# One row of 32 value-product records per head group, and the step order written anew around it, in a macaron block on 8 cores

## The chip, the cores and the metric

The kernel runs as one program on all 8 cores of one Trainium2 chip. Each core computes one of the eight 128-row tiles of the output; it gets all eight tiles of the input, with its own tile first, and there is no traffic between cores. The metric is the device time of the slowest core in microseconds. Engines are named as the profile names them: PE (TensorE matmul), PEld (its weight loads), DVE (VectorE), ACT (ScalarE), POOL (GpSimd), SP (SyncE, which issues the DMAs).

## What is computed

The reference takes x of 1024 rows by 256 columns and adds three layers to it, each after a layer norm:

```python
x = x + 0.5 * ffn(layernorm(x))     # 8 experts of 96 hidden units, top 2 by router score
x = x + attention(layernorm(x))     # 16 heads of 16; q, k, v, out = (x @ basis.T) @ (amp*cos(phase)).T
x = x + 0.5 * ffn(layernorm(x))     # the same expert weights again
# ffn: hidden = silu(gate) * up for all experts, out = sum over experts of weight * hidden @ down
# attention: softmax(q @ k.T / 4) @ v over all 1024 rows
```

## The kernel before, in words

Keys and values are needed for all 1024 rows, so every core runs the first feed-forward layer and the key and value projections on all eight tiles, in two blocks of four tiles (512 rows); queries, the output projection and the last feed-forward layer are for its own tile alone. Products in float32 are split into a high and a low part (hi by ACT, lo by DVE or POOL as the difference) and made of three passes.

All work is cut into steps, and one hand-written list, `stages`, sets the order. Each engine walks the whole list and issues the instructions that are its own part of a step; between engines there are only semaphores. So the list fixes the order on each engine, and a step early on one engine may be waited for by another much later. The steps that matter here:

- G and U (L877): gate and up products of one sixth of the hidden units for a block, six matmul passes of 512 columns each. ACT takes silu of G (L572), DVE multiplies with U out of PSUM (L765), POOL weighs with the route (WEIGH, L446), ACT makes the high part (HI, L500), DVE the low part (LO, L700). DOWN (L990) multiplies with the down weights, 24 + 12 matmuls per tile, and waits for LO piece by piece. G and U use two banks in turn, so U number q waits until DVE has read U number q-2. `feat` has five buffers, so silu of G number n waits for LO number n-5.
- ROUTE and TOP (L929, L953, and DVE from L667): router scores and the top 2 of a block; SPREAD (L896) turns the weights.
- KEY, KEY_REST, QUERY, VALUE (L1021, L1029, L1040): keys and queries are cut into three bfloat16 parts, which SP stacks by DMA (L396, L403) for the score products.
- MAX i (L1071), i from 0 to 31, a head of one key block: one matmul of 512 columns, from which DVE reads the largest score of each query (L795, `neg_max`). Two banks in turn: MAX i waits for the reading of MAX i-2.
- PARTS g (DVE, L802 to L804) after the four MAX of head group g (eight groups), and TURN_MAX g (L1080, four matmuls with two stationary columns), which ACT copies (L588) into the rows of the queries that subtract the maximum.
- SCORES i (L1093): four matmuls of 128 columns, one for each key tile, with the keys stationary; ACT takes the exponential (L595) into `probs` (in the tensor `many`). Two banks in turn: SCORES i waits for the exponential of SCORES i-2. SCORES of group g wait for the copy of TURN_MAX g.
- PV (L1111): values times probabilities. Before, one step PV g,kt is one key tile of a head group: four matmuls, one for each head, in which 32 columns are stationary and each writes its own 32 partitions of one bank. Each float32 matmul is two records in the trace, so a step is 8 records, and there are 32 such steps. The first step of a group waits for the exponentials of its four heads.
- PV_OUT g (ACT, L598) copies a group's sums, TURN_PV g (L896) turns them, and DVE adds them up (L823, L826 to L830). AT, X and Y (L896, L1046, L1056) make the output projection.
- The last layer: GU2 (L1125, L1139), UP2 and GATE2 (DVE, L840 and L846), HID2 (POOL L481, DVE L852), HT (L896), DOWN2 (L1159).
- WARM (L908): matmuls of the identity whose result nobody reads.

## Time and profile before

| | |
|---|---|
| median of 3 runs | 142.23 us (142.16 to 143.59) |
| the profiled execution | 142.51 us, of which the span of the slowest core is 140.7 us |
| spans of the eight cores | 138.0 to 140.7 us |
| instructions | 2800 |

The span runs from the first to the last instruction of a core; the time also holds what lies around it, 1.8 us here. Times of the trace are counted from the start of a core's span. A row "x2" or "x4" is that many instructions in a row, with the time from the start of the first to the end of the last; matmuls overlap in the pipeline, so the pitch from start to start is shorter than what one lasts.

### The profile page before, as it was taken

The numbers are of one execution on the slowest core, as the hardware profiler recorded it, in microseconds if no ns is written. First come the engines' busy times: TensorE is split into PE (matmuls) and PEld (weight loads), VectorE is DVE, ScalarE is ACT, GpSimd is POOL, SyncE is SP. The second block draws the span as 40 slices with busy tenths as digits, with TensorE's granted clock in tenths as the row PEclk, the third lists the DMA queues.
The fourth block names the chain that finished last, engine by engine and source line by source line (L and its number), as shares of the span: only waits on it lengthen the run. The fifth ranks groups of instructions, "written<-read, shape, count | busy, mean of one in ns | idle before, by whom it ended". The sixth has DMA issues, their size and how long they took to land.

```text
span 140.7 us, 2800 instructions; the slowest of 8 cores (138.0 to 140.7 us)
## 1 busy us (share of the span) xinstructions
PE 128.7 (91%) x1038; PEld 100.2 (71%) x1038; DVE 98.5 (70%) x257; ACT 73.5 (52%) x145; POOL 47.3 (34%) x56
## 2 busy tenths in 40 slices
PE   5988899996799999999999998969999999989992
PEld 5977587884479999888798965546556655558981
DVE  0233999789897747747696498999888865354771
ACT  4007647571445033644857037698877888822340
POOL 4024989839963218673257020000000000001030
PEclk9999999999779999999999999999999999999999
DMA  3899910000500000000025750007710000000001
GB/s 82 66 265 406 326 73 0 0 2 0 129 20 5 0 0 2 9 2 5 0 62 155 204 146 1 5 7 210 196 41 0 5 0 5 0 5 0 0 0 40
DMA packets 7029, 8.70 MB, mean 62 GB/s; under 512 B 936, under 2 KB 5224, under 8 KB 7016
## 3 DMA queue, kind: packets, MB, share of 16 engines
q1 hardware_dynamic: 7016, 8.53, 21.9%
q8 instruction: 8, 0.13, 0.4%
q14 instruction: 5, 0.04, 0.1%
HBM read 4.27 MB, written 0.13 MB: 31 GB/s over the span
## 4 chain that ended last, share of the span: by engine, by line
PE 62%; DVE 15%; DMA 7%; ACT 5%; issue 5%; POOL 2%; SPq 2%; POOLq 1%; DVEq 0%
PE bank L877 19%; PE bank L990 10%; DMA x<-x_in 7%; PE bank L1111 7%; PE bank L1093 6%; PE bank L1071 5%; PE bank L896 3%; DVE feat L765 2%; PE bank L929 2%; PE bank L1159 2%; DVE xt_lo L716 2%; ACT many L595 1%; PE bank L908 1%; ACT qs L588 1%; PE bank L1139 1%
## 5 line engine op out<-in xcount | busy, mean ns | idle before, releaser
L795 DVE TENSOR_REDUCE neg_max<-bank 128x1 f32<-128x512 f32 x32 | 20.9, 685 | 3.3 <-PE bank L1071 3.1
L460 POOL TENSOR_TENSOR rstd<-var_eps,minus_half 128x4 f32<-128x4 f32 (+1 forms) x5 | 4.7, 945 | 49.7 <-DVE var_eps L642 44.5
L446 POOL TENSOR_TENSOR feat<-feat,route_w 128x512 f32<-128x512 f32 x12 | 17.8, 1498 | 10.3 <-DVE feat L765 5.8
L595 ACT ACTIVATE many<-bank 128x512 f32<-128x512 f32 x32 | 18.4, 598 | 3.3 <-PE bank L1093 1.6
L990 PE MATMUL bank<-down_hi,big 128*128 128x256 f32 x96 | 18.5, 284 | 0.2 <-DVE big L700 0.2
L908 PE MATMUL bank<-ident 128*128 128x128 f32 x100 | 15.4, 310 | 2.1 <-POOL minus_half L431 1.5
L908 PEld LDWEIGHTS bank<-ident 128*128 128x128 f32 x100 | 14.6, 225 | 2.4 <-POOL minus_half L431 1.5
L572 ACT ACTIVATE feat<-bank 128x512 f32<-128x512 f32 x12 | 7.2, 600 | 17.4 <-PE bank L877 14.3
L990 PEld LDWEIGHTS bank<-down_hi,big 128*128 128x128 f32 x96 | 15.2, 188 | 0.6 <-DVE big L700 0.4
L990 PE MATMUL bank<-down_lo,big 128*128 128x256 f32 x48 | 13.4, 278 | 0.0
L1111 PE MATMUL bank<-many,v_mem 128*32 128x128 f32 x256 | 12.8, 283 | 0.2 <-ACT many L595 0.2
L628 DVE BATCH_NORM_STATS2 stats<-x 128x6 f32<-128x256 f32 x16 | 6.3, 419 | 9.2 <-DMA x<-x_in 9.1
L1093 PE MATMUL bank<-qs,big 98*128 98x128 bf16 x128 | 12.2, 220 | 0.1
L700 DVE TENSOR_TENSOR big<-feat,big 128x512 fp32r<-128x512 f32 x12 | 11.5, 976 | 1.1 <-ACT big L500 1.0
L1071 PE MATMUL bank<-big,qs 96*128 96x512 bf16 x32 | 11.5, 385 | 0.3 <-DVE neg_max L795 0.2
L1093 PEld LDWEIGHTS bank<-qs,big 98*128 98x128 bf16 x128 | 8.2, 97 | 5.0 <-issue 3.3
L765 DVE TENSOR_TENSOR feat<-feat,bank 128x512 f32<-128x512 f32 x12 | 8.1, 682 | 4.8 <-PE bank L877 2.7
L500 ACT CAST big<-feat 128x512 fp32r<-128x512 f32 x12 | 7.3, 621 | 5.9 <-POOL feat L446 5.9
L877 PE MATMUL bank<-xt_hi,up_hi 128*128 128x512 f32 x24 | 7.6, 399 | 2.3 <-DVE feat L765 2.3
L990 PEld LDWEIGHTS bank<-down_lo,big 128*128 128x128 f32 x48 | 9.0, 188 | 0.1
L716 DVE TENSOR_TENSOR xt_lo<-bank,xt_hi 128x512 fp32r<-128x512 f32 (+2 forms) x11 | 6.2, 589 | 4.0 <-ACT xt_hi L518 4.0
L877 PE MATMUL bank<-xt_hi,gate_hi 128*128 128x512 f32 x24 | 8.4, 432 | 0.7 <-POOL gate_lo L466 0.7
(190 smaller groups left out, 268.8 us busy)
## 6 DMA issues: line engine op xcount, KB each, us to landing
big<-k_cut SPq DMA_DIRECT2D x24, 128.0 KB
many<-w_gate_in SPq DMA_DIRECT2D x3, 256.0 KB, 8.6
many<-w_up_in SPq DMA_DIRECT2D x3, 256.0 KB, 8.8
many<-w_down_in SPq DMA_DIRECT2D x1, 768.0 KB, 10.1
x<-x_in SPq DMA_DIRECT2D x2, 256.0 KB, 5.0
x<-x_in SPq DMA_DIRECT2D x1, 512.0 KB, 10.1
many<-v_mem SPq DMA_DIRECT2D x4, 128.0 KB, 2.3
qs<-q_cut SPq DMA_DIRECT2D x6, 64.0 KB, 2.0
```

The source lines that it names most:

```text
L446: pool.tensor_tensor(feat[:, n % NH, :], feat[:, n % NH, :], route_w[:, g % 2, :], ALU.mult).then_inc(weighed_s, 1)
L595: act.activation(probs[:, n % PROBS, :], scores_b[n % 2], ACT.Exp, scale=SCALE).then_inc(scores_read, 1)
L700: dve.tensor_tensor(hid[:, g % 2, 1, m, :], feat[:, n % NH, :], hid[:, g % 2, 0, m, :].bitcast(F32), ALU.subtract).then_inc(hid_lo_s, 1)
L716: dve.tensor_tensor(lo, seen_as(t_b[n], hi), hi.bitcast(F32), ALU.subtract).then_inc(t_free[t_bank[n]], 1)
L765: dve.tensor_tensor(feat[:, n % NH, :], feat[:, n % NH, :], ffn_banks(m)[1], ALU.mult).then_inc(gated_s, 1)
L795: dve.tensor_reduce(neg_max[:, n // GH, n % GH, :], max_b[n % 2], AX_X, ALU.max, negate=True).then_inc(max_read, 1)
L877: ins = pe.matmul(dst, stationary[a](dh), moving[b](dh), start=(c == 0), stop=(c == len(order) - 1))
L908: pe.matmul(banks8[st[2]][:, 0:P], ident[:, :], ident[:, :], start=True, stop=True)
L990: ins = pe.matmul(down_b[tile % 2][:, 0:D], hid[:, g, a, m, i * P:(i + 1) * P], (down_hi, down_lo)[b][:, m, :], start=(m == 0 and k == 0), ...
L1071: pe.matmul(max_b[i % 2], qs[0:PART_ROWS, h // HALF, h % HALF, :], ks[b][0:PART_ROWS, h, :], start=True, stop=True).then_inc(max_full, 1)
L1093: ins = pe.matmul(scores_b[i % 2][:, kt * P:(kt + 1) * P], ks[b][:, h, kt * P:(kt + 1) * P], qs[:, h // HALF, h % HALF, :], start=True, st ...
L1111: ins = pe.matmul(pv_b[g % 2][32 * j:32 * j + 32, 0:P], v1[:, b * BT + kt, hg * GH + j, :], probs[:, (GH * g + j) % PROBS, kt * P:(kt + 1) ...
```

## The change

Two edits. The step PV g,kt becomes PV g, which issues the sixteen matmuls (32 records) of a head group's four key tiles in a row behind one wait. And the list `stages` is written anew throughout; it holds the same steps otherwise, and the waits of the other steps are as they were. The core of the diff:

```diff
@@ the list
-              ("VALUE", 2), ("MAX", 11), ("PARTS", 2), ("SCORES", 4), ("OUT_W",), ("PV", 0, 0), ("KEY_REST", 1, 1),
-              ("MAX", 12), ("SCORES", 5), ("PV", 0, 1), ("SCORES", 6), ("MAX", 13), ("TURN_MAX", 2), ("PV", 0, 2),
...
+              ("SCORES", 3), ("PARTS", 2), ("SCORES", 4), ("VALUE", 2), ("OUT_W",), ("SCORES", 5), ("MAX", 12),
+              ("PV_OUT", 0), ("MAX", 13), ("PV", 0), ("TURN_MAX", 2), ("SCORES", 6), ("MAX", 14), ("SCORES", 7),
...
@@ the tensor engine's part of the step
-                    _, g, kt = st
+                    g = st[1]
                     b, hg = g // HG, g % HG
-                    if kt == 0:
-                        pe.wait_ge(scores_read, GH * (g + 1))
...
-                    for j in range(GH):
-                        ins = pe.matmul(pv_b[g % 2][32 * j:32 * j + 32, 0:P], v1[:, b * BT + kt, hg * GH + j, :],
-                                        probs[:, (GH * g + j) % PROBS, kt * P:(kt + 1) * P],
-                                        start=(kt == 0), stop=(kt == BT - 1))
-                    if kt == BT - 1:
-                        ins.then_inc(pv_s, 1)
+                    pe.wait_ge(scores_read, GH * (g + 1))
...
+                    for kt in range(BT):
+                        for j in range(GH):
+                            ins = pe.matmul(pv_b[g % 2][32 * j:32 * j + 32, 0:P], v1[:, b * BT + kt, hg * GH + j, :],
+                                            probs[:, (GH * g + j) % PROBS, kt * P:(kt + 1) * P],
+                                            start=(kt == 0), stop=(kt == BT - 1))
+                    ins.then_inc(pv_s, 1)
```

**The attention on PE.** In the kernel before, a stretch of head groups 4 and 5. L1111 is PV (x4 is one step of one key tile), L1093 SCORES, L1071 MAX, L896 here TURN_PV.

```order
L1111 MATMUL bank4<-many,v_mem 32x128 x4
L1093 MATMUL bank3<-qs,big 128x128 x4
L1111 MATMUL bank4<-many,v_mem 32x128 x4
L1071 MATMUL bank0<-big,qs 128x512
L1093 MATMUL bank2<-qs,big 128x128 x4
L1111 MATMUL bank4<-many,v_mem 32x128 x4
L1071 MATMUL bank1<-big,qs 128x512
L896 MATMUL bank7<-ident,feat 128x128
L1111 MATMUL bank5<-many,v_mem 32x128 x4
```

In the kernel after, PE from PV 0 on: L1108 is PV, L1077 TURN_MAX, L1090 SCORES (here 6, 7 and 8), L1068 MAX.

```order
L1108 MATMUL bank4<-many,v_mem 32x128 x16
L1077 MATMUL bank6<-ident_bf,neg_cut 2x128 x4
L1090 MATMUL bank2<-qs,big 128x128 x4
L1068 MATMUL bank0<-big,qs 128x512
L1090 MATMUL bank3<-qs,big 128x128 x4
L1090 MATMUL bank2<-qs,big 128x128 x4
L1068 MATMUL bank1<-big,qs 128x512
```

The four pieces of a group stand together now, and the SCORES and MAX that lay between them follow in a row, some of them two of a kind in a row.

**The end of the first block's gate and up products on PE.** Before, from SPREAD 0 (L896) on: G 0,5, then U 0,4 and U 0,5, and only then ROUTE 1 (L929).

```order
L896 MATMUL bank<-ident,spread 128x128 x4
L877 MATMUL bank<-xt_hi,gate_hi 128x512 x2
L877 MATMUL bank<-xt_hi,gate_lo 128x512 x2
L877 MATMUL bank<-xt_lo,gate_hi 128x512 x2
L877 MATMUL bank<-xt_hi,up_hi 128x512 x2
L877 MATMUL bank<-xt_hi,up_lo 128x512 x2
L877 MATMUL bank<-xt_lo,up_hi 128x512 x2
L877 MATMUL bank<-xt_hi,up_hi 128x512 x2
L877 MATMUL bank<-xt_hi,up_lo 128x512 x2
L877 MATMUL bank<-xt_lo,up_hi 128x512 x2
L929 MATMUL bank<-xt_hi,router 16x512 x2
L929 MATMUL bank<-xt_lo,router 16x512 x2
```

After, from the same step (L893) on: G 0,4, then ROUTE 1 (L926), G 0,5 and U 0,5.

```order
L893 MATMUL bank<-ident,spread 128x128 x4
L874 MATMUL bank<-xt_hi,gate_hi 128x512 x2
L874 MATMUL bank<-xt_hi,gate_lo 128x512 x2
L874 MATMUL bank<-xt_lo,gate_hi 128x512 x2
L926 MATMUL bank<-xt_hi,router 16x512 x2
L926 MATMUL bank<-xt_lo,router 16x512 x2
L874 MATMUL bank<-xt_hi,gate_hi 128x512 x2
L874 MATMUL bank<-xt_hi,gate_lo 128x512 x2
L874 MATMUL bank<-xt_lo,gate_hi 128x512 x2
L874 MATMUL bank<-xt_hi,up_hi 128x512 x2
L874 MATMUL bank<-xt_hi,up_lo 128x512 x2
L874 MATMUL bank<-xt_lo,up_hi 128x512 x2
```

ROUTE 1 moved from behind U 0,5 to ahead of it; the same products stand on either side otherwise.

## Rows read from the trace of the kernel before

**Rows 1.** The page, its span, then busy time (share of the span) and instructions.
```profile
span 140.7 us, 2800 instructions; the slowest of 8 cores (138.0 to 140.7 us)
PE 128.7 (91%) x1038; PEld 100.2 (71%) x1038; DVE 98.5 (70%) x257; ACT 73.5 (52%) x145; POOL 47.3 (34%) x56
```

**Rows 2.** The page, its chain of waits by engine.
```profile
PE 62%; DVE 15%; DMA 7%; ACT 5%; issue 5%; POOL 2%; SPq 2%; POOLq 1%; DVEq 0%
```

**Rows 3.** Spans and granted clock of two cores.
```profile
core 3: 139.5 us, clock 1.000
core 5: 140.7 us, clock 0.988
```

**Rows 4.** Stretches of core 5: length, then busy time of PE, PEld, DVE, ACT, POOL; clock.
```profile
84.00:96.00 12.00, 9.83 (x68) 6.34 (x67) 11.00 (x23) 9.16 (x17) 0.00 (x0) 1.00 0.08 22
96.00:124.00 28.00, 27.68 (x424) 16.23 (x423) 20.61 (x57) 22.01 (x45) 0.00 (x0) 1.00 0.18 50
```

**Rows 5.** PE in order of time, core 5: start, length, line, count.
```profile
107.30 0.64 PE L1111 MATMUL bank<-many,v_mem 128*32 128x128 f32 x16
107.88 0.33 PE L896 MATMUL bank<-ident,feat 128*128 128x128 f32 x1
108.14 0.43 PE L1111 MATMUL bank<-many,v_mem 128*32 128x128 f32 x8
108.50 0.40 PE L1093 MATMUL bank<-qs,big 98*128 98x128 bf16 x4
108.73 0.38 PE L1071 MATMUL bank<-big,qs 96*128 96x512 bf16 x1
108.95 0.39 PE L1093 MATMUL bank<-qs,big 98*128 98x128 bf16 x4
109.27 0.43 PE L1111 MATMUL bank<-many,v_mem 128*32 128x128 f32 x8
...
113.61 0.39 PE L1080 MATMUL bank<-ident_bf,neg_cut 128*2 128x128 bf16 x4
113.93 0.39 PE L1071 MATMUL bank<-big,qs 96*128 96x512 bf16 x1
```

**Rows 6.** The page, its costliest groups: the readers of MAX and of SCORES.
```profile
L795 DVE TENSOR_REDUCE neg_max<-bank 128x1 f32<-128x512 f32 x32 | 20.9, 685 | 3.3 <-PE bank L1071 3.1
L595 ACT ACTIVATE many<-bank 128x512 f32<-128x512 f32 x32 | 18.4, 598 | 3.3 <-PE bank L1093 1.6
```

**Rows 7.** DVE in order of time, core 5, in the attention.
```profile
104.69 0.16 DVE L802 TENSOR_TENSOR neg_max<-neg_max 128x4 f32<-128x4 f32 x1
...
105.17 1.28 DVE L795 TENSOR_REDUCE neg_max<-bank 128x1 f32<-128x512 f32 x2
```

**Rows 8.** ACT in order of time, core 5, in the attention.
```profile
118.73 0.57 ACT L588 CAST qs<-bank 2x512 bf16<-2x512 f32 x1
...
124.20 0.27 ACT L598 COPY feat<-bank 128x128 f32<-128x128 f32 x1 [1.40 <-PE bank L1111]
```

**Rows 9.** PE, core 5, from U 0,5 to DOWN 0,0,0.
```profile
36.11 0.70 PE L877 MATMUL bank<-xt_hi,up_hi 128*128 128x512 f32 x2 [2.27 <-DVE feat L765]
...
42.80 0.28 PE L990 MATMUL bank<-down_hi,big 128*128 128x256 f32 x1
```

**Rows 10.** PE and DVE, core 3, the same place.
```profile
36.06 0.70 PE L877 MATMUL bank<-xt_hi,up_hi 128*128 128x512 f32 x2 [2.23 <-DVE feat L765]
...
38.40 3.88 DVE L700 TENSOR_TENSOR big<-feat,big 128x512 fp32r<-128x512 f32 x3
...
41.21 0.28 PE L990 MATMUL bank<-down_hi,big 128*128 128x256 f32 x1
```

**Rows 11.** PE, core 5, where DOWN 1,0,1 starts.
```profile
75.10 0.39 PE L990 MATMUL bank<-down_hi,big 128*128 128x256 f32 x1 [0.21 <-DVE big L700]
```

**Rows 12.** DVE and POOL, core 5, in the last layer.
```profile
132.55 0.42 DVE L840 TENSOR_TENSOR route_w<-bank,chosen 128x256 f32<-128x256 f32 x1 [0.44 <-PE bank L1139]
...
133.45 1.43 POOL L481 TENSOR_TENSOR feat<-feat,route_w 128x256 f32<-128x256 f32 x2 [4.88 <-DVE feat L846]
```

More of the change, by code:

```diff
@@ L1096, in _ @@
                 elif kind == "PV":
-                    _, g, kt = st
+                    g = st[1]
                     b, hg = g // HG, g % HG
-                    if kt == 0:
-                        pe.wait_ge(scores_read, GH * (g + 1))
-                        if hg == 0:
-                            for i in (2 * b, 2 * b + 1):
-                                freed(pe, t_no[("VALUE", i, 0)])
-                        if g < 2:
-                            pe.wait_ge(x_s, TILES - 1 + g)
-                        else:
-                            pe.wait_ge(pv_read, g - 1)
-                    for j in range(GH):
-                        ins = pe.matmul(pv_b[g % 2][32 * j:32 * j + 32, 0:P], v1[:, b * BT + kt, hg * GH + j, :],
-                                        probs[:, (GH * g + j) % PROBS, kt * P:(kt + 1) * P],
-                                        start=(kt == 0), stop=(kt == BT - 1))
-                    if kt == BT - 1:
-                        ins.then_inc(pv_s, 1)
+                    pe.wait_ge(scores_read, GH * (g + 1))
+                    if hg == 0:
+                        for i in (2 * b, 2 * b + 1):
+                            freed(pe, t_no[("VALUE", i, 0)])
+                    if g < 2:
+                        pe.wait_ge(x_s, TILES - 1 + g)
+                    else:
+                        pe.wait_ge(pv_read, g - 1)
+                    for kt in range(BT):
[4 more added lines that the diff above has]
+                    ins.then_inc(pv_s, 1)
                 elif kind == "TURN_PV":
```

76 lines of the change are left out of this document (38 added, 38 removed), and 11 rows, old and new, of the table stages.

## The prediction, written before the changed kernel ran

> **What bounds the kernel now.** I read the page first, then the chain of waits, the spans of the cores, the busy times by stretch, and last PE, DVE and ACT in order of time where the change touches them. The page gives PE 91% of the span and DVE 70% [rows 1], and the chain that ended last is PE for 62% and DVE for 15% [rows 2]: PE sets the end over most of the kernel, with stretches where another engine does. The attention shows both cases [rows 4]. From 84 to 96 us PE works 9.83 of 12 us and DVE 11.00: DVE, which reads the maxima, sets the pace. From 96 to 124 us PE works 27.68 of 28 us, DVE 20.61 and ACT 22.01: PE sets the pace, and it is there that the value products lie. The reader should see in these two rows how near the others are: if PE gave up 7 us of the 28, ACT would be the bound even without a single wait.
>
> **What the new form of PV removes.** The price is in the order of time on PE [rows 5]. SCORES to MAX is 0.23 us from start to start (108.50 to 108.73) and MAX to SCORES 0.22, but SCORES to PV is 0.32 (108.95 to 109.27): going in costs 0.10. One step of 8 records holds PE for 0.36 (108.14 to 108.50), two in a row for 0.58 (107.30 to 107.88). So a further step costs 0.22, and a run of n steps 0.14 + 0.22n. Going in and out together is 0.24 for each run, however long. TURN_MAX, with two stationary columns, behaves the same way: alone it holds PE 0.32 (113.61 to 113.93), so a TURN_MAX next to a PV shares its run. Counted on PE from the first PV on, the kernel before has 28 such runs (27 with a PV, one of TURN_MAX alone), the kernel after 13 (8 with a PV, 5 of TURN_MAX alone). 15 runs at 0.24 us are 3.6 us of PE time. If the in and out are not a matter of the form of the matmul but of each accumulation starting anew, nothing is saved by grouping; the two steps in a row of one group (0.22 for the second) speak against that.
>
> The Trainium skill ("TensorEngine Tiling (Array Packing)", Key Properties) says that a change of tiling mode drains TensorE while a change of tile alone does not. The 0.24 us for each run above are what such a drain looks like here. The same page (PSUM Bottleneck) warns that faster matmuls only move the bound to the engines that empty the banks; that is the second rival below, and its price is worked out there from rows.
>
> **What the coarser order gives back.** A PV of 32 records holds PE for 0.14 + 4 x 0.22 = 1.02 us, 1.12 with the way in. Behind it DVE has at most two banks of MAX to read and ACT two of SCORES. One reading lasts 0.69 us and one exponential 0.60 [rows 6], two readings back to back 1.28 [rows 7]: a full pair covers the 1.12, a single one does not. I walked two stretches with the pitches above; a bank can be read 0.39 us after its matmul's start.
> - From PV 2 to PV 3 PE has 1.02 (PV 2) + 4 x 0.23 (SCORES) + 4 x 0.22 (MAX) + 0.32 and 0.10 (TURN_MAX 5) + 0.10 = 3.34 us. DVE has in the same time four readings at a pitch of 0.60, and PARTS, 0.48 (104.69 to 105.17 [rows 7]), so 2.9 to 3.1; ACT four exponentials, PV_OUT 0.27 and the TURN_MAX copy 0.57 [rows 8], 3.1 to 3.3. No wait of PE longer than 0.1 comes out, but the three engines are level to within a tenth.
> - From PV 0 to PV 2 there are waits. ACT's list has SCORES 5, PV_OUT 0, TURN_MAX 2, SCORES 6, so behind PV 0 it takes the copy of 0.27 and that of 0.57 before the exponential of SCORES 6; PE issues SCORES 6, MAX 14, SCORES 7, SCORES 8, and SCORES 8 needs that exponential: it waits 0.8 us. Where two SCORES stand in a row again (11 and 12, 13 and 14) the second waits for an exponential of 0.60 that has just begun: 0.5 and 0.3 us. MAX 19 waits 0.2 for a reading that KEY_REST 1,1 has pushed back on DVE.
> - Behind TURN_MAX 7 the pairs 24, 25 and 26, 27 meet ACT again: 0.4 us.
>
> That is 2.2 to 2.4 us given back of the 3.6. I take 1.2 us for the attention. Its bounds: 3.6 if no wait arises (PE stays the bound, [rows 4]), and a loss if each block starves DVE (third rival).
>
> **What else the new list moves.** Three places bear on the path, the rest lies under an engine that is busy anyway.
> - U 0,5 waits 2.27 us for DVE's reading of U 0,3, until 36.11 us [rows 9]. DVE is in a long row of work there, and its order up to that reading is the same but for one statistics instruction, so the reading comes at the same time. After, ROUTE 1 runs ahead of that wait and not behind it. On core 3 the 22 matmuls of 512 columns from U 0,5 to DOWN take 5.15 us (36.06 to 41.21 [rows 10]), 0.23 each, so ROUTE 1 with four is 0.9. On core 5 the same 22 take 6.69 (36.11 to 42.80 [rows 9]), 1.5 more, and its granted clock over the run is 0.988 against 1.000 [rows 3]: behind the gap it ran for a while at the lower of the two levels. So 0.9 us of work leaves the place behind the gap, and up to 1.5 more goes if the clock holds with a gap of only 1.3 us. But a second limit lies close: DOWN needs the fourth LO. On core 3 that ends at 42.28 (38.40 + 3.88 [rows 10]), just when PE comes to it, 1.07 us into DOWN. After, DVE has U 0,4, LO 0 to 2, U 0,5, LO 3 in a row; they are the same instructions without two short pauses, and I get LO 3 some 0.2 to 0.3 us earlier. So an undisturbed core gains 0.2 to 0.3 us, core 5 up to 1.8. As the time is that of the slowest core, and core 5 lies 1.2 us behind core 3 [rows 3], the slowest core gains 1.4 either way. If the clock falls again, core 5 still gains about 0.9; if the new order of the LO costs DVE one of them (1.3 us) more ahead of DOWN, nothing is left.
> - DOWN 1,0,1 waits 0.21 us for the last LO [rows 11]; after, one idle matmul (WARM) ahead of the last U's has moved behind them. I take 0.2 for wait and matmul together, 0 to 0.4.
> - In the last layer DVE does GATE2 0 before UP2 0. UP2 0 waits 0.44 us for its products [rows 12]; GATE2 0 fits into that wait, so POOL's first HID2, at 133.45, can start some 0.4 earlier, and of that 0.2 to 0.3 reaches the last matmul. I take 0.3.
> - At the start the change is worth nothing: ACT rounds the first gate weights before it normalises and not after, in a pause of its own, and DVE then goes through the same row of work. If those weights land late, the normalising waits behind the rounding; a cast of the same width is near the copy of 0.57 us [rows 8], so 0 to 0.6, and I take 0. KEY_REST 0,0 moves behind two more DOWN tiles on DVE, and SP stacks the keys from it; but MAX 0 and 1, which read them, are not taken by DVE before the third layer norm is done. That norm is the cover; without it the wait would be one DMA, which I leave inside the range.
>
> The sum: 142.51 (the profiled execution) - 1.2 - 1.4 - 0.2 - 0.3 = 139.4 us. The profiled execution is 0.3 above the median of the runs, 142.23, and part of the 1.4 is core 5's lag, which other executions may hold in another size. I leave it at 139.4, 2.0% under the median.
>
> **The rivals.**
> - *PE stays the bound and nothing is given back.* For it: 27.68 of 28 us busy, and DVE and ACT have 6 to 7 us of slack [rows 4]. Against it: the pairs of SCORES, and a slack that is spread unevenly. Then the whole 3.6 comes, 142.51 - 3.6 - 1.9 = 137.0.
> - *The bound goes over to the readers at once, so the attention gains nothing.* DVE is at 11.00 of 12 us up to 96 us already [rows 4], and KEY_REST 1,1 moves into the stretch behind. Of the 3.6 us all comes back as waits for exponentials and readings, and only the other places gain, or half of them: 142.51 less 1 to 1.9, about 141.
> - *The blocks starve the readers, and it is slower.* If only one MAX and one SCORES is waiting when a PV block begins, DVE runs dry: 1.12 us of block, 0.22 to the next MAX and 0.39 until it can be read, less 0.69, is 1.0 us; seven blocks give 7 us against 3.6 saved, so 142.5 + 3.4 - 1.9 = 144.0. It decides from half of the blocks on. Against it: ahead of six of the eight PV a MAX or two lie close by, and the walk from PV 2 to PV 3 shows no dry reader.
>
> **How the numbers follow.** My forecast (attention 0.5 to 2.3) gets 0.56, the full gain 0.16, no gain in the attention 0.20, slower by starving 0.08. A measurement of this kernel can tell about 1% from no change, 1.4 us. The forecast case is faster by over 1% nine times in ten, the full gain always, the no-gain case in a third (0.50 + 0.16 + 0.07); so faster 0.73, same 0.20, slower 0.07. The range goes from the full gain to just above the no-gain case: 137.0 to 141.4.
>
> **What would show it.** Right: between the first PV and the last, 13 changes into the 32-column form and no more, PV of 32 records at 1.0 to 1.1 us; PE's busy share between 96 us and the end of the attention falls from 99% to about 93%, with waits on PE for ACT L592 behind PV 0 (0.8 us) and at the SCORES pairs; U 0,5 waiting about 1.3 us, and DOWN 0,0,0 or its fourth piece waiting on DVE. Wrong: PE without waits there (first rival), DVE or ACT above 95% (second), or idle time of DVE of about 1 us behind most PV (third); a lowered clock at another place; or a row of 32 records that takes clearly more than 1.02 us, in which case the cost was in the step and not in the change of form.

## The result and the profile after

The kernel after takes 138.54 us (median of 4 runs, 137.57 to 139.38); the kernel before, timed beside it, 142.77. The ratio is 0.970, 95% interval 0.960 to 0.980. The forecast was 139.4, its range 137.0 to 141.4. The sum was close. Its terms were not: the attention and the last layer gave less than predicted, the first feed-forward layer more, and in part for a reason that the prediction did not have. In some executions the cores of one die lag at a lower granted clock; the ratios below leave those executions out, the medians hold them. The profiled execution of the kernel after took 139.38 us, 3.1 less than the 142.51 from which the prediction counted; the medians of the two kernels differ by 4.2.

The page, answering to [rows 1] and [rows 2]:

```profile
span 137.6 us, 2800 instructions; the slowest of 8 cores (133.5 to 137.6 us)
PE 124.4 (90%) x1038; PEld 101.4 (74%) x1038; DVE 96.5 (70%) x257; ACT 73.6 (53%) x145; POOL 47.7 (35%) x56
...
PE 62%; issue 11%; POOL 8%; DVE 8%; ACT 7%; POOLq 0%; DVEq 0%; ACTq 0%
```

PE works 4.3 us less than the 128.7 of before with the same 1038 matmuls, while the span is 3.1 shorter. POOL is now in the chain with 8% where it had 2%, and DVE has 8% instead of 15%: a first sign that something changed between these two.

**Where the 3.1 us went.** I cut each core's time at four instructions that both kernels have: POOL's first WEIGH, DVE's first reading of a MAX, the statistics of the last layer norm, and the last addition into x. On core 1 of the kernel after, the slowest, in order of time on POOL and DVE:

```profile
31.78 1.29 POOL L443 TENSOR_TENSOR feat<-feat,route_w 128x512 f32<-128x512 f32 x1 [1.00 <-ACT route_w L562]
```

```profile
80.16 1.88 DVE L792 TENSOR_REDUCE neg_max<-bank 128x1 f32<-128x512 f32 x3
...
124.12 0.43 DVE L632 BATCH_NORM_STATS2 stats<-bank 128x6 f32<-128x256 f32 x1 [0.48 <-PE bank L1053]
...
135.00 0.42 DVE L853 TENSOR_TENSOR x<-x,bank 128x256 f32<-128x256 f32 x1 [0.82 <-PE bank L1155]
```

The same four on core 5 of the kernel before, its slowest, stand at 31.84, 82.39, 127.11 and 138.12. Both cores come to the first WEIGH at the same time. From there to the first MAX it is 48.38 us instead of 50.55 (-2.2), from there to the statistics 43.96 instead of 44.72 (-0.8), from there to the end 10.88 instead of 11.01 (-0.1). The table below has these three stretches for every kernel that ran. The other cores agree within 0.1 us in the last two. In the first, cores whose granted clock stayed up lie apart from those where it fell for some microseconds, so it has two columns. The stretch ahead of the first WEIGH differs by 1.6 to 3.2 us between the cores of one run; the first turning of x already starts anywhere from 10.5 to 13.1 us in the kernel before. A clock that falls ahead of the first WEIGH lengthens that stretch and is in neither column.

| kernel | median us (runs) | ratio to before | WEIGH to MAX, clock up | same, clock fell | MAX to statistics | to the end |
|---|---|---|---|---|---|---|
| before | 142.2 to 142.8 (3 to 19) | 1 | 49.1 to 49.5 | 50.1 to 50.6 | 44.7 | 11.0 |
| after | 138.54 (4) | 0.970 [0.960, 0.980] | 46.5 to 46.8 | 48.2 to 48.4 | 43.9 to 44.0 | 10.9 |
| early_new | 140.00 (4) | 0.981 [0.977, 0.984] | 46.5 to 46.8 | 48.2 to 48.4 | 44.7 | 11.0 |
| attn_new | 141.84 (10) | 0.993 [0.989, 0.997] | 49.1 to 49.4 | 50.7 to 50.9 | 43.9 | 10.9 |
| pv_pieces | 149.26 (4) | 1.047 [1.043, 1.050] | 46.6 | 48.1 to 48.4 | 50.7, or 53.7 to 54.0 | 10.9 |
| g04_behind_xt1 | 142.75 (10) | 1.004 [0.999, 1.008] | 49.4 to 49.5 | 50.7 to 50.8 | 44.7 | 11.0 |
| route1_ahead | 142.42 (10) | 0.999 [0.993, 1.004] | 49.4 to 49.6 | 50.8 | 44.7 | 11.0 |
| down_cast_early | 143.27 (10) | 1.007 [1.003, 1.011] | 48.5 to 48.8 | 50.1 to 50.4 | 44.7 | 11.0 |
| cast_early_down_late | 141.40 (11) | 0.993 [0.990, 0.997] | 47.4 to 47.6 | none | 44.7 | 11.0 |
| idle_matmuls_in_wait | 137.75 (4) | 0.969 [0.966, 0.973] | 46.5 to 46.8 | none | 43.9 | 10.9 |
| down0_behind_g11 | 136.71 (4) | 0.960 [0.955, 0.966] | 45.7 to 45.9 | none | 43.9 | 10.9 |
| attn_reordered | 138.26 (6) | 0.968 [0.961, 0.975] | 46.5 to 46.6 | 48.2 to 48.4 | 43.4 | 10.9 |
| both_reordered | 136.27 (4) | 0.962 [0.954, 0.969] | 45.5 to 45.9 | none | 43.4 | 10.9 |
| pv7_ahead_of_at0 | 136.02 (4) | 0.956 [0.952, 0.959] | 45.6 to 45.8 | none | 43.3 | 10.9 |

The expectations count the attention from the first MAX to the first Y matmul, which is 43.6 us before and 42.5 after; the last layer norm's statistics come 1.1 us behind that matmul before and 1.3 after.

The first of the three stretches falls into two parts at DVE's fourth addition into x, the last of the first block (L773 before, L770 after). From the first WEIGH to it the slowest cores take 22.5 us instead of 23.8 (-1.35), cores whose clock stayed up 20.7 to 20.9 instead of 22.4 to 22.7 (-1.9). From it to the first MAX all eight cores take 25.9 instead of 26.6 to 26.8 (-0.8).

**The attention.** Stretches of core 1, answering to [rows 4], and PE in order of time behind PV 0, around PV 2 to PV 3 and at AT 0:

```profile
84.00:96.00 12.00, 10.77 (x104) 7.13 (x102) 10.92 (x21) 9.38 (x18) 0.00 (x0) 1.00 0.20 57
96.00:120.00 24.00, 21.42 (x348) 14.91 (x346) 18.16 (x49) 20.26 (x42) 0.00 (x0) 1.00 0.14 40
```

```profile
97.56 0.38 PE L1090 MATMUL bank<-qs,big 98*128 98x128 bf16 x4 [0.62 <-ACT many L592]
...
102.42 0.38 PE L1090 MATMUL bank<-qs,big 98*128 98x128 bf16 x4 [0.65 <-ACT many L592]
...
103.59 0.38 PE L1090 MATMUL bank<-qs,big 98*128 98x128 bf16 x4 [0.29 <-ACT many L592]
...
105.29 1.08 PE L1108 MATMUL bank<-many,v_mem 128*32 128x128 f32 x32
106.31 0.40 PE L1090 MATMUL bank<-qs,big 98*128 98x128 bf16 x4
...
108.62 1.08 PE L1108 MATMUL bank<-many,v_mem 128*32 128x128 f32 x32
...
119.64 0.33 PE L893 MATMUL bank<-ident,xn 128*128 128x128 f32 x1 [0.79 <-DVE xn L827]
```

PE works 21.42 of 24 us (89%) where it worked 27.68 of 28 (99%), and ACT, at 20.26, is close behind it. PV 2 holds PE from 105.29 to 106.31, the 1.02 us that was worked out, and PV 3 starts at 108.62, 3.33 after PV 2 (worked out: 3.34). Most waits are where the walk had them: 0.62 (0.8) behind PV 0, 0.65 (0.5) at SCORES 12, 0.29 (0.3) at SCORES 14, 0.23 (0.4) in two pieces behind TURN_MAX 7. The one of 0.2 at MAX 19 does not come, and one that the walk did not have does: AT 0 waits 0.79 us for DVE.

PE's work from the first PV to the first Y matmul, idle matmuls left out, falls from 28.63 to 24.60 us. Of these 4.03, 0.67 is SCORES 5, MAX 12 and MAX 13, which now stand ahead of PV 0 (pitches of 0.23, 0.22 and 0.22). That leaves some 3.4 us for the 15 runs, 0.22 each. The gaps in that work grow from 0.84 to 3.32 us, by 2.5, of which an idle matmul of two records fills 0.4.

**The first feed-forward layer.** U 0,5 does not wait at all; on no core has PE any wait there. The next wait of PE is inside DOWN 0,0,0, and behind it the clock falls on cores 1, 2, 4 and 6. Core 1, PE:

```profile
40.58 0.39 PE L987 MATMUL bank<-down_hi,big 128*128 128x256 f32 x1 [0.73 <-DVE big L697]
...
42.12 1.09 PE L874 MATMUL bank<-xt_hi,gate_hi 128*128 128x512 f32 x2
```

and by microsecond (the column behind POOL's is the granted clock; 0.50 of full speed is the level of 1.2 GHz):

```profile
41.00:42.00 1.00, 1.00 (x10) 0.87 (x8) 1.00 (x2) 0.31 (x1) 0.66 (x1) 1.00 0.06 16
42.00:43.00 1.00, 1.00 (x5) 0.79 (x4) 0.86 (x3) 0.31 (x1) 0.00 (x0) 0.65 0.00 0
43.00:44.00 1.00, 1.00 (x4) 0.81 (x3) 0.97 (x13) 0.00 (x0) 0.00 (x0) 0.50 0.00 0
```

Where most of the wait at U 0,5 went is seen on DVE and POOL. HOLO is the step of three DVE instructions that make the weights of the attention's projections; down_lo, POOL's part of SPLIT down, is the low part of a piece of the down weights. Core 3 of the kernel before, whose clock stayed up: the three HOLO instructions ahead of the reading of U 0,3, then POOL beside them.

```profile
30.82 1.40 DVE L789 TENSOR_TENSOR v_mem<-v_mem 128x512 f32<-128x512 f32 x1
32.25 1.40 DVE L790 TENSOR_SCALAR v_mem<-v_mem 128x512 f32<-128x512 f32 x1
33.68 1.64 DVE L791 TENSOR_TENSOR v_mem<-v_mem 128x512 f32<-128x512 f32 x1
35.24 0.68 DVE L765 TENSOR_TENSOR feat<-feat,bank 128x512 f32<-128x512 f32 x1
```

```profile
30.39 1.28 POOL L466 TENSOR_TENSOR down_lo<-many,down_hi 128x512 fp32r<-128x512 f32 x1 [2.21 <-ACT down_hi L512]
31.84 4.60 POOL L446 TENSOR_TENSOR feat<-feat,route_w 128x512 f32<-128x512 f32 x3 [0.18 <-ACT route_w L565]
```

The same core of the kernel after:

```profile
29.68 0.67 DVE L786 TENSOR_TENSOR v_mem<-v_mem 128x512 f32<-128x512 f32 x1
30.39 0.43 DVE L787 TENSOR_SCALAR v_mem<-v_mem 128x512 f32<-128x512 f32 x1
30.85 1.69 DVE L788 TENSOR_TENSOR v_mem<-v_mem 128x512 f32<-128x512 f32 x1
32.47 1.27 DVE L762 TENSOR_TENSOR feat<-feat,bank 128x512 f32<-128x512 f32 x2
```

```profile
28.23 1.47 POOL L463 TENSOR_TENSOR down_lo<-many,down_hi 128x512 fp32r<-128x512 f32 x1
30.70 4.80 POOL L443 TENSOR_TENSOR feat<-feat,route_w 128x512 f32<-128x512 f32 x3 [0.99 <-ACT route_w L562]
```

Two of three identical DVE instructions last 0.67 and 0.43 us instead of 1.40 and 1.40. POOL's down_lo is over when they begin, and the first WEIGH has hardly started. From the start of HOLO to the reading of U 0,3 it is 2.79 us instead of 4.42.

Three cores of the kernel before (2, 4 and 7) already have the short HOLO, as down_lo is over in time there. They pay elsewhere: SPREAD 0 waits 0.9 us for DVE, U 0,5 still waits 0.6, DOWN 0,0,0 waits 1.0, and behind that the clock falls. So the short HOLO is a part of the gain and not the whole of it.

### The profile page after: what moved, and what is told of

The parts are those of the page before. It is cut to its first block, busy times and chain, and to the rows that moved or that the text cites. A ratio compares the mean times of both kernels' runs of the same rounds, so it can differ in the third digit from the quotient of the medians.

```text
span 137.6 us, 2800 instructions; the slowest of 8 cores (133.5 to 137.6 us)
## 1 busy us (share of the span) xinstructions
PE 124.4 (90%) x1038; PEld 101.4 (74%) x1038; DVE 96.5 (70%) x257; ACT 73.6 (53%) x145; POOL 47.7 (35%) x56
## 3 DMA queue, kind: packets, MB, share of 16 engines
q1 hardware_dynamic: 7016, 8.53, 22.7%
## 4 chain that ended last, share of the span: by engine, by line
PE 62%; issue 11%; POOL 8%; DVE 8%; ACT 7%; POOLq 0%; DVEq 0%; ACTq 0%
PE bank L874 19%; PE bank L987 10%; PE bank L1108 6%; POOL feat L443 6%; PE bank L1090 5%; PE bank L893 4%; PE bank L1068 4%; PE bank L1135 3%; ACT many L592 2%; PE bank L905 2%; PE bank L1155 2%; PE bank L950 1%; DVE big L697 1%; ACT qs L585 1%; PE bank L1077 1%
## 5 line engine op out<-in xcount | busy, mean ns | idle before, releaser
L443 POOL TENSOR_TENSOR feat<-feat,route_w 128x512 f32<-128x512 f32 x12 | 18.5, 1557 | 7.3 <-ACT route_w L562 6.4
L592 ACT ACTIVATE many<-bank 128x512 f32<-128x512 f32 x32 | 17.8, 597 | 3.2 <-PE bank L1090 2.7
L905 PE MATMUL bank<-ident 128*128 128x128 f32 x100 | 14.1, 299 | 3.2 <-DMA x<-x_in 1.6
L987 PEld LDWEIGHTS bank<-down_hi,big 128*128 128x128 f32 x96 | 15.7, 193 | 1.6 <-DVE big L697 1.3
L905 PEld LDWEIGHTS bank<-ident 128*128 128x128 f32 x100 | 13.3, 213 | 3.6 <-DMA x<-x_in 1.8
L1090 PE MATMUL bank<-qs,big 98*128 98x128 bf16 x128 | 11.8, 219 | 1.8 <-ACT many L592 1.6
L1090 PEld LDWEIGHTS bank<-qs,big 98*128 98x128 bf16 x128 | 8.2, 97 | 5.8 <-issue 2.1
L1068 PE MATMUL bank<-big,qs 96*128 96x512 bf16 x32 | 11.3, 384 | 0.8 <-DVE neg_max L792 0.8
L1108 PE MATMUL bank<-many,v_mem 128*32 128x128 f32 x256 | 8.6, 276 | 0.0
L874 PE MATMUL bank<-xt_hi,gate_lo 128*128 128x512 f32 x24 | 7.9, 411 | 0.0
```

What stands on the lines that cost most here:

```text
L443: pool.tensor_tensor(feat[:, n % NH, :], feat[:, n % NH, :], route_w[:, g % 2, :], ALU.mult).then_inc(weighed_s, 1)
L592: act.activation(probs[:, n % PROBS, :], scores_b[n % 2], ACT.Exp, scale=SCALE).then_inc(scores_read, 1)
L874: ins = pe.matmul(dst, stationary[a](dh), moving[b](dh), start=(c == 0), stop=(c == len(order) - 1))
L905: pe.matmul(banks8[st[2]][:, 0:P], ident[:, :], ident[:, :], start=True, stop=True)
L987: ins = pe.matmul(down_b[tile % 2][:, 0:D], hid[:, g, a, m, i * P:(i + 1) * P], (down_hi, down_lo)[b][:, m, :], start=(m == 0 and k == 0), ...
L1068: pe.matmul(max_b[i % 2], qs[0:PART_ROWS, h // HALF, h % HALF, :], ks[b][0:PART_ROWS, h, :], start=True, stop=True).then_inc(max_full, 1)
```

## The experiments

All expectations were on record before their runs. Line numbers in a kernel differ by a line or so from those of its parent.

### The two halves of the new list

early_new has the new order up to the third layer norm and the old one behind it, with the old PV steps; attn_new is its counterpart.

```diff
@@ early_new, against before
-    stages = [("SPLIT", "router", 0), ("STATS", 0, 0), ("STATS", 0, 1), ("WARM", 15, 7), ("STATS", 0, 2), ("LN", 0),
+    stages = [("SPLIT", "router", 0), ("STATS", 0, 0), ("STATS", 0, 1), ("STATS", 0, 2), ("LN", 0),
...
-              ("STATS", 3, 2), ("DOWN", 1, 3, 1), ("WARM", 3, 2),
+              ("STATS", 3, 2), ("DOWN", 1, 3, 1),
               ("LN", 3), ("VALUE", 0), ("MAX", 0), ("MAX", 1), ("VALUE", 1),
@@ attn_new, against after
-    stages = [("SPLIT", "router", 0), ("STATS", 0, 0), ("STATS", 0, 1), ("STATS", 0, 2), ("LN", 0),
+    stages = [("SPLIT", "router", 0), ("STATS", 0, 0), ("STATS", 0, 1), ("WARM", 15, 7), ("STATS", 0, 2), ("LN", 0),
...
-              ("STATS", 3, 2), ("DOWN", 1, 3, 1),
+              ("STATS", 3, 2), ("DOWN", 1, 3, 1), ("WARM", 3, 2),
               ("LN", 3), ("MAX", 0), ("MAX", 1), ("VALUE", 0),
```

> The new order up to the third layer norm, the old order and the four-step PV behind it. Theory 1 (most of the gain lies ahead of the attention): from POOL's first weighing to DVE's first reading of a maximum a core takes 46.5 to 46.8 us (48.2 to 48.4 where the clock falls) instead of 49.2 to 50.5, the attention still 43.6, and the time is 2.5 to 3.3 us below before. Theory 2 (as predicted, 1.6 us from the early part): 1.6 us below. Theory 3 (the gain is PV's): within 0.5 us of before.

> The old order up to the third layer norm, the new order with 32 records of PV in a row behind it. Theory 1: the attention takes 42.5 to 42.7 us instead of 43.6, the time is 0.8 to 1.1 us below before. Theory 3 (all of the 3.6 us of the form changes comes): 3 us below or more. Theory of no gain: within 0.3.

The halves add: 0.981 x 0.993 = 0.974 against 0.970 for the whole. The stretches came out as the first theories had them; the times lie at the low end for early_new (2.5 us) and just under for attn_new (0.7). The long runs of records and their order are worth 0.8 us in the attention, and the last layer 0.14. The larger part is the new order of the first layer. In early_new HOLO lasts 0.67, 0.43 and 1.69 us on core 0, as in the kernel after.

The order is not all that differs there: three WARM steps (10 of the 1038 records) stand behind QUERY_REST and among the last DOWN of the kernel before, and the kernel after has them in the attention. In the second block, from the fourth to the eighth addition into x on core 3, PE is idle for 0.35 of 25.3 us before and for 0.18 of 24.45 in early_new, which has six records of idle matmuls less in it. So PE's own work sets that part, and it became shorter. How much of the 0.8 is the idle matmuls and how much their place and the order, no run tells apart.

### The value products in pieces again

pv_pieces has the kernel after's list, but PV 0 to 6 in four pieces with the SCORES and MAX that follow between them, 29 runs in the 32-column form instead of 13.

```diff
-              ("PV_OUT", 0), ("MAX", 13), ("PV", 0), ("TURN_MAX", 2), ("SCORES", 6), ("MAX", 14), ("SCORES", 7),
+              ("PV_OUT", 0), ("MAX", 13), ("PV", 0, 0), ("TURN_MAX", 2), ("PV", 0, 1), ("SCORES", 6), ("PV", 0, 2),
+              ("MAX", 14), ("PV", 0, 3), ("SCORES", 7),
```

> The new order throughout, but each PV except the last is issued in four pieces of 8 records among the steps that follow it, so that PE goes 29 times into the 32-column form instead of 13. If each run costs 0.24 us and the waits for exponentials behind a block (1.6 us in the changed kernel) go: 16 x 0.24 - 1.6 = 2.2 us more in the attention than the changed kernel, 44.7 to 45.1 us. If the waits stay: 3.8 more. If grouping itself is worth nothing and only the order counts: the attention within 0.5 us of 42.6.

The direction is right, the size far over what was expected: 50.7 us instead of 43.9 for the stretch on the three cores whose clock stayed up. From the first PV to the first Y matmul PE's busy time goes from 24.99 to 29.32 us, +4.3, which is 0.27 for each of 16 runs (0.24 was the price read before). Its idle time goes from 2.9 to 5.4, +2.5. This part is the fault of the edit: ACT's list keeps PV_OUT 0 ahead of the exponential of SCORES 6, and it now waits until the last piece is done. ACT and then PE, core 0:

```profile
94.83 0.27 ACT L597 COPY feat<-bank 128x128 f32<-128x128 f32 x1 [1.92 <-PE bank L1110]
```

```profile
96.47 0.38 PE L1092 MATMUL bank<-qs,big 98*128 98x128 bf16 x4 [1.37 <-ACT many L594]
```

On the five other cores the clock fell at 118 to 121 us, for 10 us, and the stretch took 53.7 to 54.0. So the direction of the price is shown and its size is 0.22 (after against before) to 0.27 (here); what the run shows besides is the cost of pieces in a list made for blocks.

### Is it only where G 0,4 stands, or ROUTE 1?

g04_behind_xt1 is the kernel before with G 0,4 behind XT 1 (HOLO then begins one G earlier). route1_ahead is the kernel before with ROUTE 1 ahead of U 0,5, the move to which the prediction gave most of its 1.4 us.

```diff
@@ g04_behind_xt1
-              ("G", 0, 3), ("G", 0, 4), ("XT", 1), ("HOLO",),
+              ("G", 0, 3), ("XT", 1), ("G", 0, 4), ("HOLO",),
@@ route1_ahead
-              ("HI", 1), ("U", 0, 4), ("U", 0, 5), ("LO", 1), ("WEIGH", 2), ("WEIGH", 3), ("WEIGH", 4), ("HI", 2), ("ROUTE", 1),
+              ("HI", 1), ("U", 0, 4), ("ROUTE", 1), ("U", 0, 5), ("LO", 1), ("WEIGH", 2), ("WEIGH", 3), ("WEIGH", 4), ("HI", 2),
```

> The kernel before with one step moved: G 0,4 behind XT 1. Theory 1 (DVE's three instructions on the weights of the projections ran long beside POOL, and come clear of it when the turning of block 1 is one G earlier): the first two last 0.7 and 0.4 us on all cores instead of 1.4 each on five, the reading of U 0,3 comes 1.3 to 1.8 us earlier on those, PE's wait ahead of U 0,5 falls from 2.3 to under 1 us, and the time falls by 0.5 to 2 us. Rival (the earlier reading came from the statistics step or the order of the weight splits): those lengths stay and the time is within 0.4 us of before.

> The kernel before with one step moved: ROUTE 1 ahead of U 0,5. It tests the term as the prediction put it. Theory 1 (the gain at U 0,5 came from DVE, and ROUTE 1 alone does little): U 0,5 waits 1.3 us instead of 2.2 and still until 36.1; PE then waits for LO 3 inside DOWN 0,0,0 about as much as it saved, so undisturbed cores gain 0 to 0.3 us; cores whose clock fell gain up to 1.5 if it holds; time -0.2 to -1.0. Theory 2 (ROUTE 1 in the wait is the whole early gain): from WEIGH to DOWN 0.9 us less on every core and the time 1.5 us or more down.

g04_behind_xt1 missed: it does nothing. XT 1 on ACT comes earlier, and so does the cast behind it that releases POOL's down_lo, which still runs beside HOLO (1.7, 1.4 and 1.6 us). My reason, that an earlier turning is enough, fell; what sets the kernel after apart is that POOL is done with down_lo first. route1_ahead went as its first theory had it:

```profile
35.87 0.70 PE L876 MATMUL bank<-xt_hi,up_hi 128*128 128x512 f32 x2 [1.39 <-DVE feat L764]
...
41.53 0.39 PE L989 MATMUL bank<-down_hi,big 128*128 128x256 f32 x1 [0.60 <-DVE big L699]
```

The wait at U 0,5 shrinks by 0.9 us on PE, another of 0.60 us appears at LO 3, the stretch is not shorter, and cores 0 and 1 still show a fallen clock. The time was expected 0.2 to 1.0 us lower and is the same: the move by itself is worth nothing that these runs show (0.999, interval 0.993 to 1.004). What it is worth beside a short HOLO was not run.

### DVE beside POOL

down_cast_early is the kernel before with one step moved, so that down_lo runs in a pause of POOL.

```diff
-              ... ("U", 0, 2), ("TOP", 0), ("G", 0, 3), ("G", 0, 4), ("XT", 1), ("HOLO",), ("U", 0, 3), ("LO", 0), ("SPLIT", "down", 2),
+              ... ("U", 0, 2), ("TOP", 0), ("SPLIT", "down", 2), ("G", 0, 3), ("G", 0, 4), ("XT", 1), ("HOLO",), ("U", 0, 3), ("LO", 0),
```

> The kernel before with one step moved: the split of the third down piece (SPLIT down 2) stands right behind TOP 0 and not behind LO 0, so that POOL's down_lo runs in the pause behind POOL's 'second' (from about 28.2 us) and not beside DVE's HOLO (30.8 to 35.2 us). Theory 1 (DVE's long instructions are long because POOL works beside them; this is where the early part of the changed kernel gained what I had not predicted): the first two HOLO instructions fall from 1.4 and 1.4 to 0.68 and 0.43 us on every core, the reading of U 0,3 comes 1.6 to 1.8 us earlier, U 0,5 waits under 0.8 us instead of 2.2, and from POOL's first WEIGH to the first DOWN it is 6.9 to 8.2 us instead of 9.4 (cores without a fall of the clock); the kernel is 0.9 to 2.0 us faster. Theory 2 (HOLO is long for another reason, such as what its data depend on): HOLO keeps 1.4/1.4/1.64, the time is within 0.4 us.

DVE on core 0, then PE:

```profile
29.85 0.68 DVE L788 TENSOR_TENSOR v_mem<-v_mem 128x512 f32<-128x512 f32 x1
30.57 0.43 DVE L789 TENSOR_SCALAR v_mem<-v_mem 128x512 f32<-128x512 f32 x1
31.03 1.68 DVE L790 TENSOR_TENSOR v_mem<-v_mem 128x512 f32<-128x512 f32 x1
...
35.80 4.96 DVE L699 TENSOR_TENSOR big<-feat,big 128x512 fp32r<-128x512 f32 x3
```

```profile
33.46 0.70 PE L876 MATMUL bank<-xt_hi,up_hi 128*128 128x512 f32 x2 [0.60 <-DVE feat L764]
...
40.81 0.39 PE L989 MATMUL bank<-down_hi,big 128*128 128x256 f32 x1 [1.02 <-DVE big L699]
```

The mechanism came out as stated (HOLO 0.68, 0.43, 1.68; U 0,5 waits 0.60 instead of 2.2; first WEIGH to first DOWN 7.7 us), the time did not: 143.27, 0.7% slower than before. Of the 1.7 us won up to DOWN 0,0,0, 1.0 comes back right there as a wait for LO 3: the three LO behind each other, each beside a WEIGH, last 4.96 us, 1.65 each. In the kernel after three LO in a row take 4.08. How an LO falls against POOL's instructions moves it by some tenths of a microsecond.

The rest of the gain is lost ahead of the first WEIGH, where the table does not look. POOL's down_lo now begins just ahead of another DVE instruction, one of TOP 0 on 4 columns. Core 6, DVE, POOL and PE:

```profile
26.51 1.17 DVE L688 TENSOR_SCALAR prob<-second 128x4 f32<-128x4 f32 x1 [0.77 <-POOL second L472]
```

```profile
26.37 1.27 POOL L465 TENSOR_TENSOR down_lo<-many,down_hi 128x512 fp32r<-128x512 f32 x1
```

```profile
29.49 0.63 PE L895 MATMUL bank<-ident,spread 128*128 128x128 f32 x4 [0.84 <-DVE xt_lo L715]
```

That instruction lasts 1.17 to 1.18 us on all eight cores and 0.17 on all eight of the kernel before. The route's weights come later by it, and SPREAD 0 waits 0.7 to 0.9 us. From the first G to the first WEIGH no core takes less than 18.0 us, where the kernel before needs 17.2 to 17.5 on four of its cores. From the first G to the first MAX the cores whose clock stayed up take 66.6 to 67.6 us, and 66.4 to 66.8 before: the gain of 0.6 behind WEIGH and the loss ahead of it cancel. The move took the collision from one DVE instruction to another.

A count over three kernels (before, after, down_cast_early; 8 cores each) of DVE instructions of 128x512 bears this out. LO, whose two inputs both lie in SBUF, lasts 0.68 us with POOL idle (37 of them, median) and 1.18 (up to 1.78) where POOL is busy for over 60% of it (144). The product of U, which reads one input from a bank of PSUM, lasts 0.69 (60) and 0.68 (180), the reading of a MAX 0.68 in both cases. So it is not POOL's activity as such, but who reads from SBUF. The Trainium skill ("SBUF — State Buffer", SBUF: two separate sides) says that VectorE and GpSimd share one pair of SBUF ports under an exclusive lock, held for a whole instruction; a VectorE instruction takes part in it when it runs in a two-port mode, or when it has two SBUF inputs and the GpSimd instruction reads SBUF. The trace agrees: the first HOLO instruction begins at 30.82, down_lo ends at 31.67, and HOLO ends at 32.22, 0.55 us later, about its length of 0.67 without POOL; and the instruction of TOP 0 above ends at 27.68, where down_lo ends at 27.64. I had looked at DVE's list alone and not at POOL's beside it.

cast_early_down_late adds to that kernel the move that puts work into PE's wait; G 1,1, which stood further back in this list, comes forward with it.

```diff
+              ... ("TOP", 0), ("SPLIT", "down", 2),
...
-              ("U", 1, 0), ("WEIGH", 5), ("LO", 4), ("DOWN", 0, 0, 0), ("SPLIT", "holo", 0), ("LO", 5), ("HI", 5), ("TOP", 1),
+              ("U", 1, 0), ("WEIGH", 5), ("LO", 4), ("SPLIT", "holo", 0), ("LO", 5), ("HI", 5), ("TOP", 1), ("G", 1, 1), ("DOWN", 0, 0, 0),
```

> The kernel before with the split of the third down piece right behind TOP 0, as in the run down_cast_early, and besides DOWN 0,0,0 behind TOP 1 and G 1,1. Theory 1 (the early split did shorten the path to LO 3, and what it won was lost again because PE stood for 1.0 us inside DOWN 0,0,0 and its clock fell): with work in that place W0-to-first-MAX is 46.9 to 47.6 us on all cores instead of 48.5 to 48.8 (50.1 to 50.4 with the clock down), and the kernel is 1.5 to 3 us faster than before. Theory 2 (DVE and POOL bound the whole stretch, so PE's wait moves to the next LO): 48.4 us or more, time within 0.8 us of before.

The stretch is 47.4 to 47.6 us on all eight cores, as the first theory had it: 1.7 less than before, and 2.8 less than with a fallen clock. Only 0.7% arrives in the time (expected: 1.5 to 3 us). The same DVE instruction of TOP 0 lasts 1.17 to 1.18 us here too, and from the first G to the first WEIGH it is 18.0 us at least, so 0.5 to 0.8 of the 1.7 is lost there.

### The wait for LO 3, and the clock behind it

idle_matmuls_in_wait puts three idle matmuls ahead of DOWN 0,0,0 in the kernel after; down0_behind_g11 puts DOWN 0,0,0 behind TOP 1 and G 1,1 there.

```diff
@@ idle_matmuls_in_wait
-              ("LO", 3), ("WEIGH", 5), ("U", 1, 0), ("LO", 4), ("DOWN", 0, 0, 0), ("HI", 4), ("HI", 5), ("LO", 5),
+              ("LO", 3), ("WEIGH", 5), ("U", 1, 0), ("LO", 4), ("WARM", 3, 4), ("DOWN", 0, 0, 0), ("HI", 4), ("HI", 5), ("LO", 5),
@@ down0_behind_g11
-              ("LO", 4), ("DOWN", 0, 0, 0), ("HI", 4), ("HI", 5), ("LO", 5), ("TOP", 1), ("G", 1, 1), ("DOWN", 0, 1, 0),
+              ("LO", 4), ("HI", 4), ("HI", 5), ("LO", 5), ("TOP", 1), ("G", 1, 1), ("DOWN", 0, 0, 0), ("DOWN", 0, 1, 0),
```

> The kernel after with three idle matmuls (WARM, about 0.7 us) put ahead of DOWN 0,0,0 and nothing moved: they take the place of the wait for LO 3 without bringing any work forward. It parts the wait itself from the fall of the clock behind it. Theory 1 (the clock falls because PE stood still for 0.7 us): no core's clock falls there, and from POOL's first WEIGH to DVE's first MAX it is 46.5 to 46.8 us on all eight cores instead of 48.2 to 48.4 on some; the time is 1.0 to 1.8 us under that of the kernel after. Theory 2 (the clock falls for another reason in that stretch, and moving DOWN in the run before only happened to avoid it): some cores still show 48.2 or more, time within 0.4 us of the kernel after (138.5).

> The kernel after with one step moved: DOWN 0,0,0 stands behind TOP 1 and G 1,1 on PE, so that 2 us of work lie ahead of its wait for LO 3 (0.7 us). Theory 1 (this wait is on the path, and the fall of the clock in the 10 us behind it hangs on it): the wait goes, W-to-last-DOWN is 0.6 to 0.7 us shorter on every core, and the 1.7 us that cores 1, 2, 4 and 6 lose at the lower clock go too: the slowest core gains 0.7 (clock falls elsewhere) to 2.4 us. Theory 2 (DVE and POOL set the pace of the stretch, and PE's wait only moves to a later piece): within 0.4 us.

PE on core 4 of idle_matmuls_in_wait, and stretches of its core 1:

```profile
38.07 0.83 PE L904 MATMUL bank<-ident 128*128 128x128 f32 x6
38.65 0.36 PE L986 MATMUL bank<-down_hi,big 128*128 128x256 f32 x1
```

```profile
40.00:42.00 2.00, 1.95 (x15) 1.59 (x14) 2.00 (x3) 0.94 (x2) 1.47 (x1) 1.00 0.04 8
42.00:44.00 2.00, 2.00 (x12) 1.74 (x12) 1.80 (x16) 0.50 (x2) 0.00 (x0) 1.00 0.00 0
```

The idle matmuls bring nothing forward: cores whose clock had stayed up have the same 46.5 to 46.8 us as in the kernel after. But now all eight do, and the granted clock stays at 1.00 where it was 0.50 to 0.65. So with a standstill of 0.7 us in that place the clock fell behind it on four of eight cores of the profiled run, for 3.4 us each, which cost 1.7; with six records of idle matmuls in it the clock stayed up. In the time this is not shown: the median is 0.8 us lower, under the 1.0 to 1.8 expected, but the ratios to before, 0.969 and 0.970, are the same within their intervals. Real work in the same place does both: 45.7 to 45.9 us on every core. Its median of 136.71 us is 1.8 lower than that of the kernel after, as its first theory had it; the ratios, 0.960 and 0.970, have intervals that overlap, so the size is less sure than the stretch.

### The waits in the attention

```diff
@@ attn_reordered, against after
-              ("PV_OUT", 0), ("MAX", 13), ("PV", 0), ("TURN_MAX", 2), ("SCORES", 6), ("MAX", 14), ("SCORES", 7),
+              ("MAX", 13), ("TURN_MAX", 2), ("PV", 0), ("SCORES", 6), ("MAX", 14), ("SCORES", 7), ("PV_OUT", 0),
...
-              ("SCORES", 11), ("SCORES", 12), ("PARTS", 4), ("MAX", 20), ("SCORES", 13), ("PV_OUT", 1), ("SCORES", 14),
-              ("MAX", 21), ("TURN_MAX", 4), ("MAX", 22), ("SCORES", 15), ("MAX", 23),
+              ("SCORES", 11), ("PARTS", 4), ("MAX", 20), ("SCORES", 12), ("MAX", 21), ("SCORES", 13), ("PV_OUT", 1),
+              ("TURN_MAX", 4), ("SCORES", 14), ("MAX", 22), ("SCORES", 15), ("MAX", 23),
@@ pv7_ahead_of_at0, against both_reordered (which is attn_reordered with DOWN 0,0,0 moved as above)
-              ("TURN_PV", 5), ("AT", 0), ("PV_OUT", 7), ("TURN_PV", 6), ("PV", 7), ("WARM", 1, 4), ("TURN_PV", 7),
+              ("TURN_PV", 5), ("PV", 7), ("TURN_PV", 6), ("PV_OUT", 7), ("AT", 0), ("TURN_PV", 7), ("WARM", 1, 4),
```

> The kernel after with the places mended at which PE waits for ACT: TURN_MAX 2 ahead of PV 0, PV_OUT 0 behind SCORES 7, and SCORES 11 to 15 taken in turn with MAX 20 to 23. Theory 1 (the gain of the longer run of records, 3.6 us, is partly given back as waits for exponentials, and these come from the order): the waits behind PV 0 (0.62), at SCORES 12 (0.65) and 14 (0.29) fall to 0.2 in each case or go, DVE's first MAX to the first Y matmul is 0.6 to 1.1 us shorter than in the kernel after (42.5 us). Theory 2 (ACT and DVE are level with PE, so a wait that is taken away comes back at the next): within 0.3 us.

> The kernel after with both changes of order that helped alone: DOWN 0,0,0 behind TOP 1 and G 1,1, and the attention taken in turn around PV 0 and SCORES 11 to 15. The two stretches don't touch, so the gains should add: 45.8 us from WEIGH to the first MAX, 42.0 from there to the first Y, 136.71 less 0.5, about 136.2 us. If the attention's 0.5 is only visible where another core is late, 136.7.

> The kernel both_reordered with PV 7 and TURN_PV 6 ahead of AT 0, which waits 0.79 us for DVE while PV 7 behind it could start 0.4 us earlier (its last exponential ends at 116.82, PV 7 starts at 117.29). Theory 1 (the end of the attention is a chain through PV 7, and AT 0 in front of it costs 0.4 us, a term that the prediction had left out): the first MAX to the first Y is 41.5 to 41.7 us instead of 42.03, the time about 135.8 us. Theory 2 (AT 0 is on the chain itself and is now late): 42.0 or more.

attn_reordered takes 0.5 us from the attention (43.9 to 43.4), just under the 0.6 to 1.1 of its first theory: the waits at SCORES 12 and 14 go, 0.34 stays behind PV 0, and two new ones of 0.3 each come, one for a TURN_MAX and one for a MAX. both_reordered has both short stretches, 45.5 to 45.9 and 43.4, as expected; its time (136.27, ratio 0.962) is not told apart from that of down0_behind_g11 alone (0.960). In pv7_ahead_of_at0 PV 7 starts 0.4 us earlier as meant, but the end gains only 0.06: PV 7 itself waits 0.84 us for its exponentials, and TURN_PV 7 now waits for DVE.

```profile
114.53 1.08 PE L1107 MATMUL bank<-many,v_mem 128*32 128x128 f32 x32 [0.84 <-ACT many L591]
...
116.28 0.30 PE L892 MATMUL bank<-ident,feat 128*128 128x128 f32 x1 [0.30 <-DVE feat L822]
```

The last kernel, 136.02 us, is 6 us under before, and clear of the kernel after (ratios 0.956 and 0.970); the 0.25 between it and both_reordered is not told apart by these runs.

## Why the prediction was right, and where it was wrong

- *The price of a run and of 32 records* (0.24 and 1.02 us): held. PV 2 takes 1.02 to the hundredth; a run comes to 0.22 from before to after and to 0.27 in pv_pieces.
- *The attention gives 1.2 us net of 3.6*: it gave 0.8. The mechanism held, and the waits fell where the walk had them. Both sides of the term were a little off: the runs gave 3.4 for 3.6, and the gaps took 2.5 for 2.2 to 2.4. AT 0's wait of 0.79 us ahead of PV 7 was not in the walk, and others were shorter than in it. Taking that wait from in front of PV 7 gave only 0.06 us in pv7_ahead_of_at0, so it is not shown to be where the missing 0.4 went.
- *The bound goes partly to ACT*: right. PE fell from 99% to 89% (predicted 93%), ACT is at 84% and is the releaser of the waits. Neither the first rival nor the third came.
- *"the reading comes at the same time"*, of U 0,3 on DVE: this is the step that failed. The order of DVE's instructions is the same but their durations are not, as POOL's stands differently beside them. The reading comes 1.6 us earlier after the start of HOLO on five cores of the kernel before, and U 0,5, predicted to wait 1.3 us, waits for nothing.
- *ROUTE 1 into the wait, 0.9 us and up to 1.5 of clock*: the move is worth nothing by itself (route1_ahead). The cover that the prediction named (DOWN waits for the fourth LO) did take its place, 0.60 us there and 0.7 in the kernel after. The first block still gave 1.35 us on the slowest cores, near the 1.4 of the sum. That is luck: the same part gave 1.9 on undisturbed cores, where 0.2 to 0.3 was predicted, and the clock fell again, so the 1.5 of the clock did not come. Of the 1.9, the short HOLO alone is 0.6 (down_cast_early: 21.9 to 22.1 us for 22.4 to 22.7). The other 1.2 or so belongs to the rest of the new order there, among it ROUTE 1 beside the short HOLO and three LO in 4.08 us; no run parts it, and its cause stays open.
- *The clock may fall again*: it does, on four cores of the profiled run, one wait further on than predicted, behind DOWN 0,0,0's.
- *DOWN 1,0,1 and the idle matmul, 0.2*: the wait of 0.21 is still 0.15 on core 1 and 0.14 on core 3, yet the second block gave 0.8, the term that was furthest off in the sum. Three WARM steps left it and not one, and PE sets its pace.
- *The last layer, 0.3*: it gave 0.14. POOL's HID2 starts 0.46 us earlier behind the last turning (3.71 us for 4.17), as worked out, but the third piece then waits 0.80 us for ACT's silu, which takes back a good half.
- *The start, 0*: not seen apart from the spread of the first WEIGH.

The sum agreed (3.1 predicted, 3.1 measured in span) by luck in its terms: the first layer was put too small by 0.6 (1.4 and 0.2 for 2.2), the attention and the last layer too large by 0.6 together.
